# First feed-forward with the keys, and outputs with the second feed-forward, each as one stage

**Trace summary.** One profiled execution on the slowest core, in us unless ns is written; L12 is line 12 of the kernel. 1 busy time (PEld: TensorE's weight loads), 2 busy tenths in 40 slices (PEclk: granted clock), 3 DMA queues, 4 the chain that ended last, 5 costly groups with the idle time before them and its releaser, 6 DMA issues. The chain is left out here.

```text
span 1184.7 us, 29764 instructions
## 1 busy us (share of the span) xinstructions
PE 940.2 (79%) x11460; PEld 726.5 (61%) x11460; DVE 810.1 (68%) x2598; ACT 528.5 (45%) x1083; POOL 294.0 (25%) x238
## 2 busy tenths in 40 slices
PE   3899999966886597878894255582799579999998
PEld 1466666646774377766792244472799436666666
DVE  6666777637986888978368797875244457776764
ACT  4677777724883122312232032001122167777774
POOL 3344333402430000000000000000588343434440
PEclk9899999987998777879897586787799889999999
DMA  4344443324875724335550000055677444434441
GB/s 139 79 116 115 110 121 107 90 96 140 259 249 152 195 70 121 96 89 143 142 169 10 2 3 4 3 145 121 185 230 233 133 88 108 107 106 115 123 116 55
DMA packets 186264, 138.79 MB, mean 117 GB/s; under 512 B 86576, under 2 KB 170928, under 8 KB 185520
## 3 DMA queue, kind: packets, MB, share of 16 engines
q1 hardware_dynamic: 173104, 112.16, 35.6%
q10 hardware_dynamic: 13056, 25.17, 6.0%
HBM read 65.93 MB, written 46.14 MB: 95 GB/s over the span
## 5 line engine op out<-in xcount | busy, mean ns | idle before, releaser
L340 DVE TENSOR_TENSOR ffn_h_rest<-ffn_ps_h,ffn_h_high 128x512 f16<-128x512 f32 x256 | 175.6, 686 | 126.1 <-ACT ffn_ps_h L437 118.8
L486 PE MATMUL ffn_ps_y<-w_ternary,ffn_h_high 128*128 128x256 f16 x1024 | 236.6, 274 | 7.4 <-DVE ffn_h_rest L340 7.4
L486 PE MATMUL ffn_ps_y<-w_ternary,ffn_h_rest 128*128 128x256 f16 x1024 | 236.6, 274 | 0.0
L436 ACT ACTIVATE ffn_h_high<-ffn_ps_h,b_columns 128x512 f16<-128x512 f32 x256 | 178.9, 699 | 79.0 <-PE ffn_ps_h L472 78.5
L472 PE MATMUL ffn_ps_h<-ffn_xT_high,w_ternary 128*128 128x512 f16 x512 | 197.4, 386 | 20.8 <-DMA ffn_xT_rest<-ffn_xn_rest 19.2
L472 PE MATMUL ffn_ps_h<-ffn_xT_rest,w_ternary 128*128 128x512 f16 x512 | 197.1, 385 | 0.0
L437 ACT ACTIVATE ffn_ps_h<-ffn_ps_h,b_columns 128x512 f32<-128x512 f32 x256 | 172.6, 674 | 0.0
L1609 POOL TENSOR_TENSOR out_v<-out_v,out_bv_rows 128x512 f32<-128x512 f32 x16 | 20.4, 1272 | 492.3 <-DMA out_v<-v_scratch 478.4
L486 PEld LDWEIGHTS ffn_ps_y<-w_ternary,ffn_h_high 128*128 128x128 f16 x1024 | 100.5, 98 | 45.6 <-DVE ffn_h_rest L340 9.9
L486 PEld LDWEIGHTS ffn_ps_y<-w_ternary,ffn_h_rest 128*128 128x128 f16 x1024 | 100.6, 98 | 32.8 <-issue 0.3
L398 POOL TENSOR_TENSOR ffn_xn_rest<-ffn_xn,ffn_xn_high 128x1024 f16<-128x1024 f32 x32 | 68.0, 2126 | 92.8 <-ACT ffn_xn_high L430 92.8
(11 more groups left out here) (162 smaller groups left out, 1697.0 us busy)
## 6 DMA issues: line engine op xcount, KB each, us to landing
ffn_x<-in_x SPq DMA_DIRECT2D x16, 512.0 KB, 3.5
x_scratch<-ffn_x_out ACTq DMA_DIRECT2D x16, 512.0 KB, 2.9
keys_x<-x_scratch SPq DMA_DIRECT2D x16, 512.0 KB, 4.4
aT_scratch<-keys_aT SPq DMA_DIRECT2D x16, 512.0 KB, 5.2
inv_aT<-aT_scratch SPq DMA_DIRECT2D x16, 512.0 KB, 4.9
out_x<-x_scratch SPq DMA_DIRECT2D x16, 512.0 KB, 4.1
x_scratch<-out_x_out ACTq DMA_DIRECT2D x16, 512.0 KB, 3.1
ffn_x<-x_scratch SPq DMA_DIRECT2D x16, 512.0 KB, 3.4
```

Source lines behind the costliest of these rows:

```text
L340: nc.vector.tensor_tensor(hl[st.s][:, f], ps_h[f % 4][:], hh[st.s][:, f], ALU.subtract).then_inc(hl_done, 1)
L436: nc.scalar.activation(hh[st.s][:, f], ps_h[f % 4][:], ACT.Gelu, bias=c.b1[:, f:f + 1])
L486: ins = nc.tensor.matmul(ps_y[t % 2][:], part[st.s][:, f, t * P:(t + 1) * P], c.w2[:, f], start=(f == 0 and part is hh), stop=(f == FC - 1 ...
```

**Timings so far.**

| what | value |
|---|---|
| time, median of 3 runs | 1192.94 us (1189.6 to 1193.38) |
| the profiled execution | 1186.47 us |
| its span | 1184.7 us |
| PE busy | 940.2 us (79%) |
| DVE busy | 810.1 us (68%) |
| ACT busy | 528.5 us (45%) |
| POOL busy | 294.0 us (25%) |
| granted TensorE clock, mean | 0.887 |
| HBM read, written | 65.93 MB, 46.14 MB |

**Reference program.**

```python
# x: (8, 1024, 256)
x = x + 0.5 * ffn(layernorm(x))
x = x + attn(layernorm(x))
x = x + 0.5 * ffn(layernorm(x))

def ffn(x):
    h = gelu(x @ ternary(W1).T + b1, approximate=False)      # width 1024
    return h @ ternary(W2).T + b2                            # width 256

def attn(x):                                                 # head width 128
    Q, K, V = x @ Wq.T + bq, x @ Wk.T + bk, x @ Wv.T + bv
    A, M = eye(128), zeros(128, 128)                         # per sequence
    for q, k, v in time:                                     # 1024 steps
        u = k / (norm(k) + 1e-6); Au = A @ u; d = 1 + u @ Au
        A = A - outer(Au, Au) / d
        M = M + outer(v, (k @ q) * Au / d)
        o = M @ q
    return O @ Wo.T + bo
```

**Change tried.** The first feed-forward and the keys stage become one function, and so do the outputs and the second feed-forward. Each new stage is a list of 22 steps, written out rather than looped. In step n the first one works on the first product of block n, the second product of block n-1 and the parts of the keys for blocks n-2 to n-5. The second one works on outputs group n, residual n-1, the first product of block n-3 and the second product of block n-4. The pieces of the other stage are put between the eight slices (f) of a feed-forward block on each engine. The keys take the block from SBUF, where the feed-forward left it, and feed-forward 2 takes the outputs from SBUF; the DRAM copy between outputs and feed-forward 2 is gone, while the result of feed-forward 1 is still stored for the outputs. To fit PSUM, `ps_h` has three buffers and not four, and the keys have one buffer for each product where they had two for some. The outputs use one PSUM buffer for the turned `z` and the scores and one for the output and the state product. Temporary tiles share the memory of `KK`, `T` and `lane_rows`.

```diff
-def feed_forward(nc, name, src, dst, c, a=None):
...
+def feed_forward_keys(nc, src, dst, m, c, a):
...
+        ps_h = [psum(f"ps_h{i}", [P, BLOCK]) for i in range(3)]
         ps_y = [psum(f"ps_y{i}", [P, D]) for i in range(2)]
+        ps_t = psum("ps_turned", [P, HC, P])
+        ps_k = psum("ps_k", [P, HC, H])
+        ps_p = psum("ps_p", [P, HC, P])
...
+        prep = Preparation(nc, ctx, a, c, [y[:, 0:1] for y in ps_y],
+                           m.KK[:, 0:NP // 2].rearrange("p (i k) j -> p i (k j)", i=2),
+                           m.KK[:, NP // 2:NP].rearrange("p (i k) j -> p i (k j)", i=2))
+
+        NALL = NBLOCK + 6
+
+        def on(n, what, *more):
+
+            if 0 <= n < NBLOCK:
+                what(n, *more)
...
+                for n in range(NALL):
+                    on(n + 1, normalise)
+                    for f in range(FC):
+                        on(n, rest, f)
+                        if n == 0:
+                            if f == 1:
+                                prep.threshold(v, 1)
+                            elif f == 4:
+                                prep.compare(v, 1)
+                            elif f == 6:
+                                prep.ternary(v, 1)
+                        if n == 1 and f == 3:
+                            v.wait_ge(prep.pool, 3)
+                            v.wait_ge(w_in, 32)
+                            units()
+                        if f < 3:
+                            for j in ((0,), (1, 2), (3,))[f]:
+                                on(n - 5, prefix, j)
+                        if f == 3:
+                            on(n - 3, add_bias)
+                        if f == 4:
+                            on(n - 2, normalise_out)
+                        if f == 6:
+                            on(n - 3, invert)
+                        if f in (2, 4, 6):
+                            on(n - 1, finish, (f - 2) // 2)
+                            on(n - 1, row_stats, (f - 2) // 2)
+                        if f == 6:
+                            on(n + 2, stats)
+                    on(n - 1, finish, BT - 1)
+                    on(n - 1, row_stats, BT - 1)
+                    on(n - 1, aggregate)
...
+                for n in range(NALL):
+                    on(n - 2, rsqrt_out)
+                    on(n + 1, split)
+                    on(n, add_bias)
+                    if n == 0:
+                        prep.leaf_constants(pool)
+                    on(n - 3, root)
+                    on(n + 2, rsqrt)
...
+                for n in range(NALL):
+                    for f in range(FC):
+                        on(n, gelu, f)
+                        if f == 0:
+                            on(n + 1, high)
+                        if f == 1:
+                            on(n - 3, copy_aT, 1)
+                        if f == 2:
+                            on(n - 2, store)
+                        if f == 4:
+                            on(n - 4, copy_uT)
+                            on(n - 3, squares)
+                        if f == 7:
+                            on(n - 2, copy_aT, 0)
+                            on(n - 3, scale_u)
...
+                def first_product(n, f):
+                    s = n % 2
+                    if f == 0:
+                        pe.wait_ge(turned[s], 32 * (n // 2 + 1))
+
+
+                    if n and f < 2:
+                        pe.wait_ge(hl_done, FC * n + f - 1)
+                    elif f >= 3:
+                        pe.wait_ge(hl_done, FC * n + f - 2)
+                    k = 0
+                    for d in range(DC):
+                        for part in (xTh, xTl):
+                            ins = nc.tensor.matmul(ps_h[f % 3][:], c.w1[:, d, f * P:(f + 1) * P], part[s][:, :, d],
+                                                   start=(k == 0), stop=(k == 2 * DC - 1))
+                            k += 1
+                    ins.then_inc(h_done, 1)
...
+                def turn_a(k, half):
+                    if half == 0:
+                        pe.wait_ge(an_done, k + 1)
+
+                        if k > 1:
+                            pe.wait_ge(uT_done, k - 1)
+                    wait(pe, aT_done, 2 * k + half)
+                    for j in range(2):
+                        for d in range(DC):
+                            i = nc.tensor.transpose(ps_t[:, 2 * j + d], an[:, 2 * half + j, d * P:(d + 1) * P],
+                                                    c.ident[:])
+                    i.then_inc(ta_done, 1)
...
+                for n in range(NALL):
+                    for f in range(FC):
+                        on(n, first_product, f)
+                        if f:
+                            on(n - 1, second_product, (f - 1) // 2, (f - 1) % 2)
+                        if n == 0 and f == 2:
+                            prep.mean(pe, 1)
+                        if f == 0:
+                            on(n - 3, turn_a, 1)
+                        if f in (1, 2):
+                            on(n - 3, product, f - 1)
+                        if f == 3:
+                            on(n - 4, turn_u)
+                        if f == 4:
+                            on(n - 4, gram)
+                        if f == 6:
+                            on(n - 2, turn_a, 0)
+                    on(n - 1, second_product, BT - 1, 1)
...
-def outputs(nc, x1, x2, m, c, a):
...
+def outputs_feed_forward(nc, x1, dst, m, c, a):
...
+        v0, vd, zT, sc, oT, M = ([m.T[:, 8 * i + 4 * s:8 * i + 4 * s + 4] for s in range(2)] for i in range(6))
+        x = [m.T[:, 48 + 8 * s:56 + 8 * s].rearrange("p (t a) d -> p t (a d)", t=GROUP) for s in range(2)]
+        x2 = [c.R[:, 16 * s:16 * s + 16].rearrange("p (t a) d -> p t (a d)", t=GROUP) for s in range(2)]
+        x2 += [sb(f"x{s}", [P, BT, D])[:] for s in range(2, NX)]
...
+        ps_s, ps_o = psum("ps_s", group), psum("ps_o", group)
+        ps_r = psum("ps_r", [P, 2, D])
+        ps_h = [psum(f"ps_h{i}", [P, BLOCK]) for i in range(3)]
+        ps_y = [psum(f"ps_y{i}", [P, D]) for i in range(2)]
...
+                for n in range(NALL):
+                    on(n - 2, normalise)
+                    for f in range(FC):
+                        on(n - 3, rest, f)
+                        if f == 0:
+                            on(n - 1, update)
+                        if f == 1:
+                            on(n - 1, residual, 0)
+                        if f == 2:
+                            on(n, mask)
+                        if f == 3:
+                            on(n - 1, residual, 1)
+                        if f == 5:
+                            on(n - 1, stats)
+                        if f in (2, 4, 6):
+                            on(n - 4, finish, (f - 2) // 2)
+                    on(n - 4, finish, BT - 1)
...
+                for n in range(NALL):
+                    for f in range(FC):
+                        on(n - 3, gelu, f)
+                        if f == 0:
+                            on(n - 2, high)
+                            on(n, copy_zT)
+                        if f == 2:
+                            on(n - 5, store)
+                        if f == 6:
+                            on(n, copy_oT)
...
+                for n in range(NALL):
+                    for f in range(FC):
+                        on(n - 3, first_product, f)
+                        if f:
+                            on(n - 4, second_product, (f - 1) // 2, (f - 1) % 2)
+                        if f == 0:
+                            on(n, turn_z)
+                        if f in (1, 3):
+                            on(n - 1, project_out, f // 2)
+                        if f == 2:
+                            on(n, scores)
+                        if f in (4, 5):
+                            on(n, attend, f - 4)
+                        if f == 7:
+                            on(n, state)
+                    on(n - 4, second_product, BT - 1, 1)
...
-    x1, x2 = dram("x1_scratch", (TOKENS, D)), dram("x2_scratch", (TOKENS, D))
+    x1 = dram("x1_scratch", (TOKENS, D))
     m = Names()
     m.qT, m.uT, m.v = (dram(f"{n}_scratch", (NP, P, P)) for n in ("qT", "uT", "v"))
     m.aT = dram("aT_scratch", (NSTEP, P, HC, DC, P))
     with ExitStack() as ctx:
         c = Names()
         constants(nc, ctx, c)
-        feed_forward(nc, "ffn1", a["x"], x1, c, a)
         with ExitStack() as own:
-            m.KK, m.T = (own.enter_context(nc.sbuf_tensor(n, [P, NP, P], F32)) for n in ("KK", "T"))
+            m.KK = own.enter_context(nc.sbuf_tensor("KK", [P, NP, P], F32))
             m.dinv = own.enter_context(nc.sbuf_tensor("dinv", [P, NP], F32))
             m.knorm, m.uq = (own.enter_context(nc.sbuf_tensor(n, [P, NP], F32)) for n in ("k_norms", "u_dot_q"))
-            keys(nc, x1, m, c, a)
+            feed_forward_keys(nc, a["x"], x1, m, c, a)
+            m.T = own.enter_context(nc.sbuf_tensor("T", [P, NP, P], F32))
```

(159 more changed lines are left out.)

897 lines of the change are left out of this document (358 added, 539 removed).

**Estimate beforehand.** TensorE was taken to bound both feed-forwards and fill the outputs, leaving its idle time in the keys and at two boundaries. Gains of 15 us (first stage) and 10 us (second) take 1193 to 1168 us, range 1147 to 1191.

**Outcome.** Change in run time: -3.0%.

The changed kernel takes 1155.52 us (median of 4 runs, 1153.46 to 1157.55), the kernel before 1191.81 us beside it (1189.6 to 1193.38): a ratio of 0.9697, 95% interval 0.9671 to 0.9722, or 36 us less. The profiled execution took 1156.12 us with a span of 1154.4 us. The kernel before has a profiled execution with a span of 1184.7 us, so what is read from the two traces adds up to 30 us and not to 36.

What follows compares the result with a forecast made beforehand.

Steps and rivals of the forecast that it cites:

- TensorE as the bound of the merged stages: Both merged stages: TensorE's work can hardly shrink; only its idle time in the keys and at two boundaries (16 and 19 us) can go.
- The first stage's own time: Feed-forward 1 merged with the keys: 297 us for 16 blocks plus 20 before and about 20 after, 337 us, plus 8 of stall.
- The gain of the first stage: Feed-forward 1 merged with the keys: 15 us gained, against keys that end at 360 us in the kernel before.
- The stall: First merged stage: 0.5 us per block, 8 us, allowed for in-order lists, three hidden-slice buffers and short keys operations crossing engines.
- The buffer worry: First merged stage: hidden slices have three buffers, not four; named among the grounds for allowing 0.5 us of stall per block.
- The second stage: Outputs merged with feed-forward 2: 19 us boundary goes, some 8 us lost in first outputs steps, 2 to stalls; gain about 10.
- No table loads: ScalarE in the merged keys work: Squares between Gelus should cost no table reloads.
- no help from DMA: Whole kernel: DMA traffic falls, but it was waited on little.
- The way to the other side: Merged blocks: ScalarE's and VectorE's in-order lists add 3 us stall in each of 29, near 1255 us; chance of slower 0.08.
- The forecast's lesser case: Merged blocks: a third of the 3 us extra stall per block gives 1200 us; chance of slower 0.08.

**Why the prediction was right, and which of its terms were off.**

**Main cause.** The gain of 36 us, where 25 were forecast, comes from TensorE's idle time, which the merges fill with products of the other stage. In the kernel before, TensorE was busy 305.1 of the first 366 us (230.41 in feed-forward 1, 1.29 at the boundary, 73.38 in the keys); after, 302.6 of the first 344 us. Its idle time there fell from 60.9 to 41.4 us, and the following stage starts 21.5 us earlier. The number of products is the same (2118), so at most the other 2.5 us come from products that ran faster; the mean granted clock was 0.99 in feed-forward 1, 0.94 in the keys and 0.97 in the merged stage. From the outputs' first product to the end it was busy 321.8 of 351.1 us and is now busy 323.6 of 337.7: idle 29.3 against 14.1 us, and 13.4 us less in time.

With the first merge alone the kernel took 1167.7 us and with the second alone 1178.8, against 1189.5 for the kernel before beside them: 21.9 and 10.8 us. Both together gave 36 (1155.5 against 1191.8 us).

The Trainium skill, Perfetto Trace Analysis, Optimization Strategy, says that where the most-contended engine changes over time, interleaving the regimes may help. Here interleaving did help, though TensorE was the busiest engine of each of the four stages before. What differed was its share: 229.85 of 236 us in feed-forward 1 and 71.54 of 88 in the keys, where VectorE (69.02) and ScalarE (64.02) were nearly as busy. The outputs had it busy 80.00 of 80 us, and there only a boundary could be had.

**TensorE as the bound of the merged stages: right.** In the steady part of the second it is busy 200.00 of 200 us. In the first it stopped once per block, for a copy of ScalarE. With that copy moved forward in ScalarE's list it was busy 180.00 of 180 us, and with eight of the 16 products of the keys' multiplication left out of each block as well, the block went from 18.0 to 17.15 us and TensorE stayed full.

**The first stage's own time: right in sum, by errors that cancel, which is luck.** The forecast had its last product at 345 us (20 to begin, 297 for 16 blocks at 18.6 us, 8 of stalls, 20 for the last block's chain); it ended at 344.4. But the block without its stop takes 18.0 us, not 18.6, since the share of the feed-forward was taken from a stretch that held its slow first products and its tail. The first product starts at 17.0 us, 3.8 us earlier than before (20.8), as TensorE no longer waits for the second weights' sums ahead of it. On the other side, 10.8 us of waits in the first two blocks had not been counted, and behind them products ran at the lower of the two clock levels (1.2 GHz): after TensorE had stood for 3.2 us the granted clock was 0.50 from 24.7 to 30 us and a product of 0.38 us took 0.63 us, and the mean from 20 to 40 us was 0.77, where it was 0.92 in the kernel before. At 60 us the changed kernel had done 151 products and the kernel before 176, so the earlier start is no part of the gain.

**The gain of the first stage: mis-sized, 15 us forecast, 21.5 us in the trace and 21.9 by the time of that merge alone.** The term at fault is the time it is compared with. The forecast took 360 us as the end of the keys, which was the edge of the stretch that had been read. The keys' last product ends at 364.4 us, 20.0 us after that of the changed kernel, and the next stage begins at 367.7.

**The stall: too small, and one of the causes named.** The forecast allowed 0.5 us per block and named in-order lists, three hidden-slice buffers and short keys operations that cross engines. In the steady part it was 0.66 us by the profile and 0.9 by the pace. It came from the order of one list and not from the slices' buffers, on which there was no wait from 60 to 320 us: ScalarE's copy of the turned keys input stood behind a wait of 1.4 us for VectorE, the copy that waited, and two Gelu passes. With it moved ahead of them the kernel took 1142.6 us, 12.9 less. The buffer worry was not idle, since three buffers in the unmerged kernel cost 12.9 us (1203.7 against 1190.7); in the merged one, where the slices are spaced out (19.0 us per block instead of 14.0), no such wait shows. At the start the 10.8 us of waits on the slices' buffers remain. In the same stretch, 18 to 62 us, it was 1.0 us with four buffers and 7.2 us with three in the unmerged kernel, so having three has a part in them; VectorE also prepares the second weights there, between the slices, in pieces of up to 2.3 us.

**The second stage: near, 10 us forecast, 13.4 in the trace and 10.8 by the time of that merge alone.** The boundary of 19 us went, the filling gave some back (TensorE busy 53.43 of the first 63.3 us), and the 2 us allowed for stalls were not used up: from 880 to 1140 us TensorE did not stop. The terms as forecast (19 less 8 less 2) give 9 us and not 10.

**No table loads, and no help from DMA: right.** Square between Gelus brought no load of ScalarE's tables. With the removed traffic put back as loads that nothing reads (139.09 MB, 113.92 without), the time was 1154.8 us against 1155.5 without them.

**The way to the other side did not happen.** It needed 3 us of stall per block more than allowed from ScalarE and VectorE, four fifths full. They were 76% full in the steady part of the changed kernel (137.2 and 137.3 of 180 us), and ScalarE held TensorE back by that one copy. With it moved they were 80% full, with the eight products left out as well up to 83% (147.8 and 150.3 us), and neither held TensorE back. The forecast's lesser case, a third of that stall, comes to 1197 us and not 1200 by its own terms.

**What to carry to other kernels.**

For a merge of two stages, add the busy time that the bounding engine needs for both and compare it with the time from the first instruction of the one stage to the first of the stage behind the other; what is idle in between can be gained, and a stage that already fills the engine offers only its boundary. Read that end from an event in the trace, not from the edge of a chosen stretch. After the merge, look for a wait that repeats once per block and ask whether what is waited for stood behind something slower in its engine's list: here moving one call was worth a third of the whole change.

**What the runs showed that was not expected.**

- A wait that the profile shows as 0.66 us slowed each block by 0.9 us (113.9 against 108.2 us for six blocks).
- ScalarE and VectorE, each with its fixed order of work and 80 to 83% busy, did not hold back TensorE at 180.00 of 180 us, even with few buffers.
- Three buffers for eight slices cost 0.5 us per block (14.44 against 13.95 us) in the plain feed-forward, and no wait for them shows in the steady part of the merged one.
- The unchanged middle of the program, from the factorisation's first product to that of the outputs, took between 465.9 and 472.9 us in the profiled executions of eight kernels, with the same code. The difference of two single profiled executions is therefore uncertain by several us. The parts before and behind that middle vary less: with the same code the first took 367.7 and 370.6 us and the last 351.1 and 352.6 us.
